# Expert gates moved from the experts' outputs to their inputs, with one PSUM accumulation and all convolutions first

**Profile.** The page is one execution under the profiler, slowest core; times in us unless marked ns, Lnnn a source line. Parts: engine busy times, 40 slices in busy tenths (PEclk is TensorE's granted clock), DMA queues, the critical chain, the costliest instruction groups (busy, mean ns, idle before and its releaser), DMA issues.

```text
span 175.8 us, 2685 instructions
## 1 busy us (share of the span) xinstructions
PE 149.8 (85%) x845; PEld 82.4 (47%) x845; DVE 113.5 (65%) x378; ACT 83.0 (47%) x158; POOL 86.4 (49%) x96
## 2 busy tenths in 40 slices
PE   6783969788689999999899999879999967999840
PEld 6672657676555765263539234253823413322230
DVE  2824076769567987983598799859876585332344
ACT  2211233224156457835680876638077653687500
POOL 4771066616740117843295198339519543965510
PEclk9998799999999999999999999999999999999975
DMA  4577502520450000000000000000000000000000
GB/s 111 151 231 214 209 2 57 138 73 10 124 140 0 4 2 2 0 0 4 0 0 30 0 4 2 0 0 0 30 2 4 0 0 0 0 30 0 4 2 30
DMA packets 2818, 7.06 MB, mean 40 GB/s; under 512 B 676, under 2 KB 1444, under 8 KB 2788
## 3 DMA queue, kind: packets, MB, share of 16 engines
q0 software_dynamic: 1280, 4.72, 9.3%
q1 hardware_dynamic: 1328, 1.96, 3.6%
q10 hardware_dynamic: 196, 0.21, 0.4%
HBM read 6.36 MB, written 0.52 MB: 39 GB/s over the span
## 4 chain that ended last, share of the span: by engine, by line
PE 56%; POOL 12%; issue 11%; DVE 10%; DMA 3%; ACT 3%; another core or an unknown queue 2%; POOLq 1%; ACTq 0%; DVEq 0%
PE bank L645 15%; PE bank L662 14%; PE bank L609 7%; PE bank L651 5%; POOL win L275 4%; PE bank L570 3%; POOL moe L292 3%; DVE scaled L983 3%; DMA win_first<-in_emb,window_at 2%; POOL ln_rstd L281 2%; ACT hidden L421 2%; PE bank L690 2%; PE bank L628 2%; PE bank L538 1%
## 5 line engine op out<-in xcount | busy, mean ns | idle before, releaser
L421 ACT ACTIVATE hidden<-bank,ffn_raw 128x512 f32<-128x512 f32 x64 | 40.5, 684 | 21.4 <-PE bank L645 21.4
L645 PE MATMUL bank<-z_t,w_sb 64*128 64x512 f32 x128 | 39.5, 629 | 0.7 <-ACT hidden L421 0.7
L292 POOL TENSOR_TENSOR moe<-moe,scaled 128x512 f32<-128x512 f32 x23 | 30.1, 1307 | 19.7 <-DVE scaled L983 19.2
L983 DVE SCALAR_TENSOR_TENSOR scaled<-bank,ffn_raw,gate_bc 128x512 f32<-128x512 f32 x32 | 23.9, 748 | 22.0 <-PE bank L662 20.2
L662 PE MATMUL bank<-hidden,ffn_raw 128*64 128x512 f32 x128 | 34.5, 618 | 1.0 <-DVE scaled L983 0.9
L281 POOL TENSOR_TENSOR ln_rstd<-ln_var,minus_half 128x4 f32<-128x4 f32 x12 | 13.3, 1110 | 40.0 <-DVE ln_var L867 39.8
L427 ACT ACTIVATE gate_bc<-bank 128x512 f32<-128x512 f32 x32 | 19.0, 594 | 6.8 <-PE bank L651 6.6
L609 PEld LDWEIGHTS bank<-hv,probs 128*128 128x128 f32 x128 | 14.7, 192 | 4.0 <-issue 3.8
L651 PE MATMUL bank<-gates_t,spread 64*128 64x512 f32 x32 | 16.0, 500 | 0.6 <-ACT gate_bc L427 0.6
L662 PEld LDWEIGHTS bank<-hidden,ffn_raw 128*64 128x64 f32 x128 | 6.3, 134 | 21.5 <-DVE scaled L983 11.9
L609 PE MATMUL bank<-hv,probs 128*128 128x65 f32 x128 | 15.4, 277 | 0.9 <-DVE probs L920 0.9
(11 more groups left out here) (126 smaller groups left out, 215.1 us busy)
## 6 DMA issues: line engine op xcount, KB each, us to landing
ffn_raw<-in_ffn_cols SPq DMA_DIRECT2D x1, 524.0 KB, 8.9
w_sb<-in_w SPq DMA_DIRECT2D x1, 512.0 KB, 7.2
out<-y_out SPq DMA_DIRECT2D x4, 128.0 KB, 1.7
turned_raw<-in_turned_small ACTq DMA_DIRECT2D x1, 176.5 KB
conv_w<-in_conv_chunks SPq DMA_DIRECT2D x1, 160.0 KB
id_bc<-in_id_row SPq DMA_DIRECT2D x1, 128.0 KB
win<-in_emb,window_now POOLq DMA_INDIRECT x8, 3.5
rows_raw<-in_rows_bc SPq DMA_DIRECT2D x1, 72.0 KB
```

The source lines that it names most:

```text
L292: pool.tensor_tensor(moe[:, :], moe[:, :], now, ALU.add).then_inc(moe_added, 1)
L421: act.activation(hidden[:, e % (2 * HIDDEN_PAIRS), :], ps_up[e % UP_SLOTS][:, :], ACT.Relu, bias=b1_cols[:, e:e + 1]).then_inc(hidden_made, 1)
L645: nc.tensor.matmul(ps_up[a][:, :], w1_sb[half, pair, :], z2_t[b % 2][half, :], start=True, stop=True).then_inc(up_ps, 1)
L983: nc.vector.scalar_tensor_tensor(scaled[:, pair % SUM_SLOTS, :], ps_down[:, :], b2_cols[:, pair:pair + 1], gate_bc[:, pair % BC_SLOTS, :], ...
```

**Starting point.**

| what | value |
| --- | --- |
| time, median of 3 runs | 180.86 us (180.85 to 182.63) |
| profiled execution | 177.74 us, its span 175.8 us |
| TensorE matmul busy | 149.8 us, 85% of the span |
| VectorE, ScalarE, GpSimd busy | 113.5, 83.0, 86.4 us |
| granted TensorE clock, mean | 0.973 |
| ScalarE gate copies (L427) | 32 of 594 ns |
| VectorE scaling (L983) | 32 of 748 ns |
| GpSimd sums (L292, L289) | 27 of about 1.3 us, 35.2 us |
| chain that ended last | TensorE 56%, GpSimd 12%, issue 11%, VectorE 10%, ScalarE 3% |

**Reference program.**

```python
h  = einsum(emb[clip(x + offsets)], conv_W) + conv_b      # 9 rows of 64 per token
z1 = layernorm(h)
p  = z1 @ W;  f1 = p @ a1;  f2 = p @ a2
h  = h + elu(softmax(leaky_relu(f1[:, None] + f2[None, :], 0.01)) @ p)
z2 = layernorm(h)
top2, idx = top_k(z2 @ gate_w + gate_b, 2);  g = softmax(top2)
moe = sum_k g_k * (relu(z2 @ w1[idx_k] + b1[idx_k]) @ w2[idx_k] + b2[idx_k])
out = h + layernorm(z2 + moe) * gamma + beta
```

**Patch.** The gates, which are not negative, now multiply the experts' inputs: relu(g (W z + b)) = g relu(W z + b). Each batch transposes z2 twice side by side into 128 partitions as before; one matmul spreads a pair's gates over 128 partitions, VectorE multiplies the spread gates in PSUM with z2 and writes the result to SBUF, and this is the input of the pair's first matmuls. ScalarE applies the relu without a bias; from batch 2 on it does one tile of each pair and VectorE the other. All eight pairs accumulate into one PSUM bank, in which two more matmuls per batch have first put z2 itself and the second bias, times the gates. ScalarE copies that bank once per batch, and TensorE folds it. The gates are no longer split into two parts for a single-pass matmul.

A normalised row sums to zero, so its last element is redundant: it is replaced by a constant 1, the row of the weights that belongs to it carries the bias, and the original last row of weights is subtracted from the other rows on the chip (`rotate_weights`, `rotate_gate`).

Every batch has its own window buffer and all four convolutions stand ahead of the first experts. The order of all work is written out instruction group by instruction group. The diff, cut to its core:

```diff
-            def scale_pair(b, pair):
...
-                nc.vector.scalar_tensor_tensor(scaled[:, pair % SUM_SLOTS, :], ps_down[:, :], b2_cols[:, pair:pair + 1],
-                                               gate_bc[:, pair % BC_SLOTS, :], ALU.add, ALU.mult).then_inc(scaled_made, 1)
+            def gate_z2(b, pair):
+                n = b * PAIRS + pair
+                dve.wait_ge(spread_ps, n + 1)
+                if b > 0:
+                    dve.wait_ge(up_ps, 2 * (n - PAIRS) + 2)
+                nc.vector.tensor_tensor(gated[:, pair, :], spread_banks[pair % 2][:, :], z2_t[b % 2][:, :], ALU.mult).then_inc(gated_made, 1)
+            def hide(b, pair):
+                n = b * PAIRS + pair
+                dve.wait_ge(up_ps, 2 * n + 2)
+                dve.wait_ge(down_ps, n - 1)
+                nc.vector.tensor_scalar(hidden[:, 2 * (n % 2) + 1, :], up_banks[1][:, :], 0.0, None, ALU.max).then_inc(hidden_dve, 1)
...
-            def broadcast_gates(b, pair):
...
-                nc.tensor.matmul(ps_bc[:, :], spread[:, pair, :], gates_t[:, :], start=True, stop=True).then_inc(bc_ps, 1)
+            def spread_gates(b, pair):
...
                 for a in range(2):
                     half = slice(a * H, (a + 1) * H)
+                    nc.tensor.matmul(spread_banks[a][:, :], spread[half, pair + a, :], gates_t[b % 2][half, :], start=True, stop=True).then_inc(spread_ps, 1)
+            def up(b, pair):
+                n = b * PAIRS + pair
+                pe.wait_ge(gated_made, n + 1)
+                if n > 0:
+                    hidden_ready(n - 1)
...
+                    nc.tensor.matmul(up_banks[a][:, :], w1_sb[half, pair, :], gated[half, pair, :], start=True, stop=True).then_inc(up_ps, 1)
+            def begin_down(b):
+                if b > 0:
+                    pe.wait_ge(moe_made, b)
+                nc.tensor.matmul(down_bank[0:H, :], unfold[:, :], z2_t[b % 2][0:H, :], start=True, stop=False)
+                nc.tensor.matmul(down_bank[H:2 * H, :], b2_rows[H:2 * H, :], gates_t[b % 2][H:2 * H, :], start=True, stop=False)
             def down(b, pair):
+                n = b * PAIRS + pair
+                hidden_ready(n)
                 for a in range(2):
-                    last = nc.tensor.matmul(ps_down[a * H:(a + 1) * H, :], w2_sb[:, e, :], hidden[:, e % (2 * HIDDEN_PAIRS), :],
-                                            start=True, stop=True)
+                    last = nc.tensor.matmul(down_bank[a * H:(a + 1) * H, :], w2_sb[:, 2 * pair + a, :], hidden[:, 2 * (n % 2) + a, :],
+                                            start=False, stop=(pair == PAIRS - 1))
...
+            def empty_down(b):
+                act.wait_ge(down_ps, (b + 1) * PAIRS)
...
+                act.activation(moe[:, :], down_bank[:, :], ACT.Copy).then_inc(moe_made, 1)
...
-                pool.wait_ge(scaled_made, b * PAIRS + pair + 1 + BC_SLOTS)
-                now = scaled[:, pair % SUM_SLOTS, :]
...
-                    pool.tensor_tensor(moe[:, :], moe[:, :], now, ALU.add).then_inc(moe_added, 1)
```

The order of one batch on TensorE (experts of batch 1, front of batch 2) and on VectorE, after:

```diff
+            project(2)
+            spread_gates(1, 0)
+            up(1, 0)
+            down(0, 7)
+            up(1, 1)
+            spread_gates(1, 2)
+            begin_down(1)
+            down(1, 0)
+            pe.wait_ge(s_max_made, 3)
+            attend(2)
+            up(1, 2)
+            pe.wait_ge(att_made, 3)
+            fold_experts(0)
+            down(1, 1)
+            up(1, 3)
+            spread_gates(1, 4)
+            down(1, 2)
+            pe.wait_ge(hv_made, 3)
+            turn_z2(2)
+            up(1, 4)
+            down(1, 3)
+            pe.wait_ge(gates_t_made, 2)
+            gate(2)
...
+            scores(2)
+            gate_pairs(1, 0)
+            make_probs(2)
+            gate_pairs(1, 2)
+            finish_attention(2)
+            norm_h1(2)
+            norm_h0(3)
+            norm_y(0)
+            gate_pairs(1, 4)
+            make_z2(2)
+            make_z1(3)
+            gate_pairs(1, 6)
+            choose_experts(2)
+            weigh_experts(2)
+            scores(3)
```

More of the change, by code:

```diff
@@ L145, in tower @@
-        scaled = sb("scaled", [PARTS, SUM_SLOTS, SEQ])
+        gates = sb("gates", [PARTS, TILES, PARTS])
+        gates_t = [sb(f"gates_t{n}", [PARTS, SEQ]) for n in range(2)]
+        ln = [[dict(stats=sb(f"ln{n}{m}_stats", [PARTS, TILES, 6]), moments=sb(f"ln{n}{m}_moments", [PARTS, TILES, 2]),
+                    var=sb(f"ln{n}{m}_var", [PARTS, TILES]), rstd=sb(f"ln{n}{m}_rstd", [PARTS, TILES]),
+                    centred=sb(f"ln{n}{m}_centred", [PARTS, TILES, H])) for m in range(BATCHES)] for n in range(3)]
@@ new lines, in tower, with copies_before, relus_by_act @@
+        COPIED_BY_DVE = {(0, 1), (0, 3), (1, 1), (1, 3), (2, 1), (3, 1)}
+        def copies_before(b, q, by_dve):
+            return sum(1 for c in range(BATCHES) for r in range(TILES)
+                       if (c, r) <= (b, q) and ((c, r) in COPIED_BY_DVE) == by_dve)
+        RELU_BY_DVE_FROM = 2 * PAIRS
+        def relus_by_act(pair, a):
+            late = max(pair - RELU_BY_DVE_FROM, 0)
+            return 2 * min(pair, RELU_BY_DVE_FROM) + late + (1 + a if pair < RELU_BY_DVE_FROM else 1)
@@ new lines, in relus_by_dve @@
+        def relus_by_dve(pair):
+            return pair - RELU_BY_DVE_FROM + 1
+        ids_in, rows_in, edge_in, conv_in, turned_in, gate_wh_in, bc_in, w1_in, last_in, ffn_in = [
+            sem(n) for n in ("ids_in", "rows_in", "edge_in", "conv_in", "turned_in", "gate_wh_in", "bc_in", "w1_in",
+                             "last_in", "ffn_in")]
+        gathered = [[sem(f"gathered{b}_{q}") for q in range(TILES)] for b in range(BATCHES)]
+        const_made, ident_made, windows_known, dve_chain, pool_chain = [
+            sem(n) for n in ("const_made", "ident_made", "windows_known", "dve_chain", "pool_chain")]
@@ L203, in tower @@
+        spread_ps, gated_made, up_ps, hidden_act, hidden_dve, down_ps, moe_made, fold_ps, out_made = [
+            sem(n) for n in ("spread_ps", "gated_made", "up_ps", "hidden_act", "hidden_dve", "down_ps", "moe_made",
+                             "fold_ps", "out_made")]
+        out_stored = [sem(f"out_stored{b}") for b in range(BATCHES)]
         block = ctx.enter_context(nc.Block())
-        def tiles(t, b):
-            return t[:, bass.ds(b * TILES, TILES), :]
         def over_h(t, n=H):
@@ L211, in over_h, with over_tiles @@
             return t.unsqueeze(2).to_broadcast([PARTS, TILES, n])
[L213 to L227, removed]
+        def over_tiles(row):
+            return row.unsqueeze(1).to_broadcast([PARTS, TILES, H])
@@ L345, in _ @@
-            iteration(BATCHES - 1, BATCHES - 2, None, False)
-            iteration(None, BATCHES - 1, None, False)
+            for a in range(2):
+                pool.iota(spread_no[a * H:(a + 1) * H, :, :], pattern=[[2, PAIRS], [1, 2], [0, H]], base=0, channel_multiplier=-1,
+                          allow_small_or_imprecise_dtypes=True).then_inc(spread_no_made, 1)
+            pool.wait_ge(spread_no_made, 2)
+            rotate_gate()
+            inverse_deviation(0, 1)
+            inverse_deviation(1, 0)
@@ new lines, in _ @@
+            pool.wait_ge(bc_in, 16)
+            add_beta(0)
+            inverse_deviation(0, 2)
+            inverse_deviation(1, 1)
+            add_beta(1)
+            inverse_deviation(1, 2)
+            inverse_deviation(0, 3)
+            add_beta(2)
+            inverse_deviation(2, 0)
+            write_y(0)
+            inverse_deviation(1, 3)
+            add_beta(3)
+            inverse_deviation(2, 1)
+            write_y(1)
+            inverse_deviation(2, 2)
+            write_y(2)
@@ new lines, in _ @@
+            copy_z2(0)
+            copy_last_rows(3)
+            copy_z1(1)
+            exp_gap(0)
+            copy_convolution(3)
+            save_h0(3)
+            copy_gates(0)
+            exps(1)
+            hide(0, 0)
+            hide(0, 1)
+            hide(0, 2)
+            exp_negative_part(1)
+            hide(0, 3)
+            copy_z1(2)
+            hide(0, 4)
+            copy_z2(1)
+            hide(0, 5)
+            exp_gap(1)
+            hide(0, 6)
+            copy_gates(1)
@@ new lines, in _ @@
+            hide(0, 7)
+            exps(2)
+            hide(1, 0)
+            empty_down(0)
+            hide(1, 1)
+            exp_negative_part(2)
+            hide(1, 2)
+            hide(1, 3)
+            copy_z2(2)
+            hide(1, 4)
+            copy_z1(3)
+            exp_gap(2)
+            hide(1, 5)
+            hide(1, 6)
+            copy_gates(2)
+            hide(1, 7)
+            exps(3)
+            hide(2, 0)
+            empty_down(1)
+            hide(2, 1)
+            hide(2, 2)
@@ L505, in _ @@
+            exp_negative_part(3)
+            hide(2, 3)
+            copy_z2(3)
+            hide(2, 4)
+            hide(2, 5)
+            exp_gap(3)
+            hide(2, 6)
+            copy_gates(3)
```

(218 more changed lines are left out.)

936 lines of the change are left out of this document (364 added, 572 removed).

**Effect.** Run time went up by 16.0%.

The changed kernel takes 209.98 us (median of 10 runs, 208.49 to 214.46), the kernel before 180.86 us in the same comparison: a ratio of 1.1601, 95% interval 1.1539 to 1.1664, so 16% slower.

The account below looks back on a forecast made before the run. TensorE was taken to bound the kernel from the first experts on. Terms of -4.7, -3, +3.4, -1.4 and +1.5 us, with gate spreading unchanged, gave about -4 us: 176.5 us, range 167 to 186 us.

Parts of the forecast that it names:

- The premise that TensorE's work bounds the loop: From the first experts on, TensorE bounds the kernel, idling mainly where batches meet, 1.8 and 2.8 us in two stretches.
- The stalls where batches meet: TensorE's waits between batches for VectorE's expert choice and GpSimd's last sum shrink by at most 4.6 us, counted -3 us.
- The other side named beforehand: VectorE's three normalisations before gating stall TensorE 3 to 4 us in three batches: 186 us; slower by over 1%: 0.30.
- The longer start: Before the first second-stage matmul, filling the longer pipeline and the longer front cost +1.5 us, an estimate.
- The shared bank's two matmuls: Starting the shared bank adds two matmuls per batch, side by side, 0.86 us, so +3.4 us.
- Spreading the gates at the same cost: TensorE's spreading of the gates costs the same as before.
- The convolution out of the loop: Batch 3's convolution, 2.3 us, and four turned tiles of some 0.6 us move to the less filled front: -4.7 us.
- The tail: The kernel's end loses a 0.75 us scaling and 1.27 us GpSimd sum, gains a copy of about 0.6 us: -1.4 us.

**Why the prediction was wrong.**

Forecast were 176.5 us, from 180.86, on the ground that TensorE bounds the experts and idles mainly where batches meet; measured were 209.98 us. The cause is that the change put VectorE on the path of TensorE's first matmuls, in a fixed order behind attention's end and the normalisations, so that TensorE was no longer bound by its own work: with all relus on ScalarE instead of VectorE, and the gating of two pairs per batch moved ahead of the end of attention, the same arithmetic took 193.70 us, which gives back 16.3 of the 29.1 us lost (the waits and the slow clock behind them). Of the remaining 12.8 us, 4.7 us are hand-offs before the first second-stage matmul, some 3 to 4 us are the shared bank's added matmuls, and the rest was not taken apart.

- **The premise that TensorE's work bounds the loop.** This is the step that failed. It was read from the kernel before, where the first matmuls took z2 as it was and ran ahead of the experts' choice; the sum then priced each term by TensorE's work. After the change TensorE waits 4.14, 3.04 and 3.72 us behind the three attentions, and stands idle for 42.9 us in all instead of 26.0.
- **The stalls where batches meet, counted as 3 us less.** The named waits did change: those for GpSimd's last sum, 3.4 us in three, gave way to 0.8 us for ScalarE's copy. But in each batch the first matmul now waits for the first gating, 3.7 us in four, so that no time was won there, and the time from one attention to the next went from 33.4 to 37.0 and from 30.7 to 36.7 us. The relief of ScalarE and GpSimd (27 and 44 us of busy time less) bought no more than that.
- **The other side named beforehand.** Three normalisations ahead of the gating (two or three in the trace) and 3 to 4 us of wait in three batches was the mechanism and its size, but it was given a chance of 0.30 (with every other way to be slower) and a time of 186 us, 24 us short of the measured one. Three things were left out. First, the relus on VectorE from batch 2 on: taking them to ScalarE gave 8.9 us (201.04 us), more than any other single edit. Second, the clock: after the wait of 4.14 us a group of first matmuls took 2.08 instead of 1.13 us; with identity matmuls in the waits the mean clock was 0.982 and the kernel took 203.95 us, so that the slow clock is about 6 us of the loss. Third, the start.
- **The longer start, counted as 1.5 us.** The first second-stage matmul came at 66.85 us instead of 55.34 us. In the variant with all relus on ScalarE, whose start is the same program and whose clock in that part was 0.97 as before, it came at 60.47 us, so 5.1 us are the order, and the rest went with the clock (0.87 in that part). Of the 5.1 us, 0.4 us had passed when the first gates were turned; from there spread, multiply, first matmul, relu, the next first matmul and the shared bank's two matmuls follow one another for 8.6 us, where it had been 3.9 us: before, the first matmuls of two pairs had been worked while the experts were being chosen.
- **The shared bank's two matmuls, +3.4 us.** Right as far as shown: without them the kernel took 189.71 instead of 193.70 us, 4.0 us less between medians and 3.2 us less at the same mean clock.
- **Spreading the gates at the same cost.** Somewhat low: 18.9 us of TensorE instead of 16.0 us, and 17.1 us in the variant with identity matmuls in the waits, at a clock of 0.982.
- **The convolution out of the loop, -4.7 us.** The work did leave the loop, but the waits hid it: both loop stretches grew. With the gating early and all relus on ScalarE they were 32.3 and 33.3 us, no shorter together than 33.4 and 30.7 us before.
- **The tail, -1.4 us.** Right: from the end of the last second-stage matmul 9.2 us before and 7.9 us after.

With all relus on ScalarE and the gating early, the kernel is still 7.6% slower than the kernel before. The traces put the difference into the start (68.9 instead of 58.6 us to the attention of batch 1) and the stretch from the attention of batch 3 to the last second-stage matmul (51.3 instead of 43.8 us). First matmuls wait in that trace 6.3 us in all for ScalarE's relus (0.7 us before) and 3.7 us for gatings; beyond the hand-offs at the start and the added matmuls no run took this apart, and it stays open.

**What to carry to other kernels.**

An algebraic move that takes work from idle engines is judged by the waits that it puts ahead of the busiest one: count, for each in-order engine, what stands in its program between the input it gets and the result that the busiest engine needs, and how much queued work the busiest engine has meanwhile. Here the queue was some 3 to 6 us and the stretch 7 to 9 us, three times. Before giving half of a short operation to a second engine "to share the load", look whether that engine's program has long work ahead of it: with all relus on a mostly idle ScalarE the kernel was 8.9 us faster than with the two sharing them.

**What the runs showed of the hardware.**

The price of a wait was not only its length. Behind idle times of 0.84 and 1.23 us with one group of matmuls between them, the next groups ran at half clock in one execution (granted clock 1.00 from 59.0 to 62.2 us, then 0.63 to 66.8 us) and at full clock in another of the same instruction order (1.00 from 54.0 to 64.0 us). L608 is the first matmuls of a pair, L592 the spreading of gates. TensorE after, at the first experts:

```profile
59.87 1.13 PE L608 MATMUL bank<-gated,w_sb 64*128 64x512 f32 x4 [0.84 <-DVE gated L992]
62.23 2.02 PE L608 MATMUL bank<-gated,w_sb 64*128 64x512 f32 x4 [1.23 <-ACT hidden L379]
63.98 1.94 PE L592 MATMUL bank<-gates_t,spread 64*128 64x512 f32 x4
```

and with all relus on ScalarE, whose start is the same program:

```profile
57.55 1.13 PE L608 MATMUL bank<-gated,w_sb 64*128 64x512 f32 x4 [1.23 <-ACT hidden L379]
58.48 1.05 PE L592 MATMUL bank<-gates_t,spread 64*128 64x512 f32 x4
```

Two equal waits (and 0.84 us ahead of the group before in both), and 2.02 or 1.13 us for the same matmuls. So the time up to the first second-stage matmul spread from 60.47 to 66.85 us over the traces of four kernels with the same start.
